# Six graph levels on one core: the update's first two iterations laid into the last iteration of the dense chain

## The chip, the core and the metric

The kernel runs on one core of one Trainium2 chip. The metric is device microseconds (us) of one execution. The engines are PE (TensorE, matrix products), DVE (VectorE), ACT (ScalarE), POOL (GpSimd, here mostly the issuer of indirect transfers) and SP (SyncE, here the issuer of the other transfers). Each engine takes its instructions in the order of its own queue; engines wait for each other by semaphores.

## The reference

25,000 edges join 100,000 nodes of 128 features; `dst` is sorted. Four graph layers follow one another, each with a residual and a layer norm over all nodes:

```
x = layernorm(x + L0(x))   # two rounds: h = x + segment_sum(norm * x[src], dst); layernorm; elu
x = layernorm(x + L1(x))   # segment_sum(relu(A x[src] + B edge_attr + A x[dst] + b), dst); relu
x = layernorm(x + L2(x))   # two SAGE rounds: x W_self + mean of neighbours W_neigh + b; relu between
x = layernorm(x + L3(x))   # segment_sum(x[src] * norm, dst)
```

Six rounds read neighbours and are the kernel's levels 0 to 5. Only nodes that some edge points to need a sum; every other node goes through the layers without one (the "dense" nodes), and so depends on no other node.

## The kernel before

**Levels.** A level reads 28 groups of 896 edges (7 tiles of 128): POOL gathers the source rows by indirect DMA into a ring, DVE weighs them, PE sums runs of equal destination within a tile (`gsum`, a product with a match matrix), the sums go to DRAM. Runs that cross tiles or groups are mended by a **carry**: `carry1` (PE, L1584) turns the tiles' end rows, `carry2` (DVE, L1590) keeps them, `carry3` (PE, L1598) adds up what reaches which tile, `carry4` (DVE, L1609 and L1612, five small operations) splits the result into three bf16 parts, `carry5` (SP, L1618) stores these in six DMAs. Then the **update** takes the 28 groups of destination rows, in 7 iterations of 4 groups (slots): SP loads the sums (L1701), the carry and its mask (L1706, L1707), the node rows (L1710) and at levels 1 and 4 a second set of rows (L1715); PE turns rows into place (`turn`, L1828) or spreads the carry (L1811), DVE adds the sums (`gather`, L1936), and the layer's own steps follow. Levels 0 to 4 store the new rows for the next level; level 5 scatters them to the output from POOL (L1795, 196 indirect DMAs behind DVE's last normalisation, L1947). At levels 3 and 4 POOL also reads 64 and 66 tables of information on the destinations (L1781), at level 2 another 66.

**The dense chain.** Dense nodes are worked on beside the edge work, since this needs no other node: `gather_beside_dense` (levels 0, 1, 3, 4, 5; level 2 has `relational_beside_dense`) runs the 28 edge groups and 4 or 5 iterations of 4 slots of the dense chain in one block. One slot is 896 nodes, taken through the whole network: transpose (`turn_x`, L282), centring products (L291), normalisations (DVE, L425 and L419), activations (ACT), a last transpose (`turn3`, L282), copy (`copy3`, L396), `hidden` (PE, L325), `relu` (ACT, L399), bias (L162) and `sage` (PE, L291), a residual (`add`, DVE L453), a square, a sum, a root and the last normalisation (`norm4`, L419), and a store (L483).

**Blocks.** Each level is a gather block and an update block. A block ends when all five engines have done their programs, SP having waited for every store; semaphores are then cleared and all engines pass a barrier (L197).

**What sets the order.** Not a scheduler: a plan gives each step a due number in thousandths of an iteration, the four slots are staggered by 250, and `staggered` walks through the plan on every engine, so that the order of each queue follows from the numbers. A step due after 1000 falls into the next tick, so the last tick of a chain of n iterations drains it: in it, only late steps of the last iteration are left. `Steps` counts the steps of a slot for the semaphores. PSUM has four places of 896 columns; in the gather block `Places` hands them out in turn to whatever PE does next, and PE waits until the last user of a place has been read. The four slots' buffers `buf` and the buffers `extra` are the same in the chain and in the update.

## Time and profile before

| | us |
|---|---|
| three runs | 4045.48, 4056.12, 4060.19 |
| their median | 4056.12 |
| the profiled execution, whole | 4054.86 |
| its span in the trace | 4053.2 |
| PE busy in the span | 3230.6 (80%) |
| DVE busy | 2817.3 (70%) |
| ACT busy | 2416.0 (60%) |
| POOL busy | 2331.1 (58%) |

The mean granted clock of TensorE was 0.92 of full speed. The first 858 us are work ahead of the levels (among it the dense chain of those nodes that edges read from, which stores the rows of every level); the six levels follow, and in the trace the update blocks of levels 0, 1, 3, 4 and 5 begin at about 1166, 1693, 2737, 3251 and 3771 us.

How to read the rows further down. A row of busy time by window has the stretch from the span's start, its length, then for PE, PE's weight loads (PEld), DVE, ACT and POOL the busy time with the number of instructions, the granted TensorE clock as a share of full speed, the busy share of the DMA engines, and GB/s. A row of the instructions in order of time has the start, the length, the engine, the line, the operation, what it writes and reads, the shape, the count if several are run together, and in brackets the idle time ahead of it and what ended that. "SPq" is SP issuing a DMA. L291 and L325 are lines of shared helpers, so the names of the tiles tell which step it is (`center` for a centring product, `w_use` for a product with weights).

### The profile page before, as it was taken

How to read it: one execution, taken by the hardware profiler on the slowest of the kernel's cores; microseconds unless marked ns; L12 is line 12 of the kernel's file. 1: busy time of each engine (PE TensorE's matmuls, PEld its weight loads, DVE VectorE, ACT ScalarE, POOL GpSimd, SP SyncE). 2: the span in 40 equal slices, each digit the busy share in tenths (PEclk: the TensorE clock that was granted, in tenths of full speed). 3: DMA queues.
4: the chain of work that ended last, by engine and by line, in shares of the span. 5: the costliest groups of instructions: out<-in, count | busy, mean ns of one | idle time of the engine just before them, and what ended most of it. 6: DMA issues, size and time to landing. Idle time of an engine off the chain costs nothing. (4 is left out here: it accounts for less than half of the span.)

```text
span 4053.2 us, 67802 instructions
## 1 busy us (share of the span) xinstructions
PE 3230.6 (80%) x24692; PEld 2877.2 (71%) x24692; DVE 2817.3 (70%) x3601; ACT 2416.0 (60%) x3788; POOL 2331.1 (58%) x2097
## 2 busy tenths in 40 slices
PE   5967899958878699687899669979799877898552
PEld 5956777747768688587798558866688776887452
DVE  6957788848867588587455768872288866888431
ACT  0036899837757588576465248864488734888210
POOL 5774677747733677022765637715377262773476
PEclk8978999979989899899899889999899988999766
DMA  2343677558766465474786865528556396553541
GB/s 70 100 148 102 206 248 253 210 179 286 268 224 239 160 194 178 146 254 169 229 258 213 276 222 179 191 100 272 197 178 197 105 338 244 180 189 126 175 152 53
DMA packets 310956, 780.76 MB, mean 193 GB/s; under 512 B 73823, under 2 KB 102705, under 8 KB 310712
## 3 DMA queue, kind: packets, MB, share of 16 engines
q1 hardware_dynamic: 245112, 667.11, 46.6%
q0 software_dynamic: 62720, 101.20, 10.5%
q10 hardware_dynamic: 2880, 9.18, 0.6%
q8 instruction: 156, 2.56, 0.3%
q14 instruction: 88, 0.72, 0.1%
HBM read 467.64 MB, written 312.10 MB: 192 GB/s over the span
## 5 line engine op out<-in xcount | busy, mean ns | idle before, releaser
L1307 POOL DMA_INDIRECT ring<-level,idx_lvl x784 | 866.0, 1105 | 454.0 <-issue 237.4
L425 DVE TENSOR_REDUCE small<-buf 128x7 f32<-128x896 f32 x560 | 602.6, 1082 | 368.6 <-ACT buf L358 335.3
L291 PEld LDWEIGHTS psum<-center,buf 128*128 128x128 f32 x5880 | 716.9, 200 | 154.7 <-issue 82.0
L291 PE MATMUL psum<-center,buf 128*128 128x128 f32 x5880 | 753.8, 286 | 91.5 <-ACT buf L353 72.4
L282 PE MATMUL psum<-ident,buf 128*128 128x128 f32 x4312 | 581.8, 282 | 246.2 <-DMA buf<-in_x_dram 88.6
L282 PEld LDWEIGHTS psum<-ident,buf 128*128 128x128 f32 x4312 | 492.2, 145 | 302.1 <-issue 104.4
L386 ACT ACTIVATE buf<-psum,cols 128x896 f32<-128x896 f32 x560 | 596.1, 1098 | 85.8 <-PE psum L282 85.7
L358 ACT ACTIVATE buf<-psum 128x896 f32<-128x896 f32 x420 | 383.4, 916 | 250.8 <-PE psum L291 249.2
L419 DVE TENSOR_TENSOR buf<-psum,small 128x896 f32<-128x896 f32 x448 | 479.7, 1082 | 36.7 <-ACT small L378 35.5
L1936 DVE TENSOR_TENSOR buf<-psum,extra 128x896 f32<-128x896 f32 x168 | 182.5, 1086 | 257.5 <-PE psum L1811 139.6
L1781 POOL DMA_INDIRECT info<-node,idx_node x196 | 187.0, 954 | 266.6 <-POOLq L197 207.8
L446 DVE SCALAR_TENSOR_TENSOR buf<-buf 128x896 f32<-128x896 f32 x252 | 270.8, 1087 | 85.7 <-ACT buf L386 84.6
L1828 PE MATMUL psum<-ident,buf 128*128 128x128 f32 x1764 | 234.8, 284 | 76.0 <-DMA buf<-level 31.6
L353 ACT COPY buf<-psum 128x896 f32<-128x896 f32 x140 | 126.7, 905 | 276.7 <-DMA extra<-in_x_dram,idx_src 199.7
L1821 PE MATMUL psum<-center,buf 128*128 128x128 f32 x1960 | 282.3, 303 | 4.8 <-POOL buf L1772 4.0
L1795 POOL DMA_INDIRECT out_dram<-buf,idx_out x196 | 192.7, 983 | 157.7 <-DVE buf L1947 98.5
L1299 POOL DMA_INDIRECT ring<-in_x_dram,idx_dst x196 | 216.5, 1105 | 106.3 <-issue 59.1
L1828 PEld LDWEIGHTS psum<-ident,buf 128*128 128x128 f32 x1764 | 208.1, 148 | 95.0 <-DMA buf<-level 30.3
L1811 PE MATMUL psum<-carry_in 128*128 128x128 bf16 x1176 | 105.1, 236 | 207.8 <-DVE buf L1936 95.4
L325 PE MATMUL psum<-buf,w_use 128*128 128x512 f32 (+1 forms) x560 | 249.0, 569 | 26.8 <-ACT buf L396 26.8
L1821 PEld LDWEIGHTS psum<-center,buf 128*128 128x128 f32 x1960 | 265.0, 216 | 5.2 <-POOL buf L1772 4.2
L1947 DVE TENSOR_TENSOR buf<-psum,small 128x896 f32<-128x896 f32 x140 | 149.8, 1085 | 158.9 <-DMA out_dram<-buf,idx_out 132.2
(207 smaller groups left out, 6279.4 us busy)
## 6 DMA issues: line engine op xcount, KB each, us to landing
level<-buf SPq DMA_DIRECT2D x280, 448.0 KB, 3.6
extra<-sums SPq DMA_DIRECT2D x168, 448.0 KB
buf<-level SPq DMA_DIRECT2D x168, 448.0 KB
sums<-extra SPq DMA_DIRECT2D x140, 448.0 KB, 6.2
buf<-in_x_dram SPq DMA_DIRECT2D x112, 448.0 KB, 5.4
out_dram<-buf SPq DMA_DIRECT2D x112, 448.0 KB, 2.5
extra<-match SPq DMA_DIRECT2D x105, 448.0 KB
ring<-match SPq DMA_DIRECT2D x35, 448.0 KB
```

The source lines that it names most:

```text
L282: mm = pe.transpose(ps(j)[:, t * P:(t + 1) * P], B(j, k)[:, t * P:(t + 1) * P], self.ident)
L291: mm = pe.matmul(ps(j)[:, at], B(j, k)[:, at], m, start=not bias, stop=not bias or last_of_bank(t))
L325: mm = pe.matmul(ps(j)[:, lo:hi], self.w_use[:, 2, :], B(j, 1)[:, lo:hi], start=True, stop=True)
L358: step(act.activation(B(j, 2), ps(j), ACT.Square))
L386: step(act.activation(B(j, o), ps(j), func, bias=self.cols[:, 2 + l:3 + l], scale=self.cols[:, l:l + 1]))
L419: return dve.tensor_tensor(wide(o), wide(rows), small[:, j, r, :].unsqueeze(2).to_broadcast([P, G, P]), ALU.mult)
L425: step(dve.tensor_reduce(small[:, j, 4 if last else 0, :], wide(B(j, 5 if last and not source else 2)), AX_X, ALU.add))
L446: step(dve.scalar_tensor_tensor(out=B(j, 4), in0=B(j, 2), scalar=1.0, in1=B(j, 3), op0=ALU.min, op1=ALU.add))
L1299: pool.indirect_dma_start(out=ring[:, 5 + n % 3, k * P:(k + 1) * P], out_offset=None, in_=env["x"], in_offset=bass.IndirectOffsetOnAxis(ap ...
L1307: pool.indirect_dma_start(out=rows[n % IN][:, k * P:(k + 1) * P], out_offset=None, in_=table, in_offset=bass.IndirectOffsetOnAxis(ap=idx_l ...
L1821: mm = pe.matmul(ps(j)[:, at], a[:, at], b, start=(n == 0 and not opened), stop=last and (not opened or last_of_bank(t)))
L1828: mm = pe.transpose(ps(j)[:, at], rows[:, at], I)
```

## The change

At levels 0, 1, 3, 4 and 5 the gather block and the update block become one block, `gather_then_update`, without the clearing and the barrier between them; level 2 keeps its two blocks. `update_rows` is split: `update_programs` returns the programs of each engine, and these are called by the small `update_rows` (level 2) or by the joined block. The arithmetic of a step is unchanged.

A new function `followed` writes each engine's order. The dense chain runs as before up to its last tick. The steps of that tick and those of the update's iterations 0 and 1 are then sorted into one list by numbers of one table: an update step stands at `start`, plus `turn` for iteration 1, plus `gap` (or `next_gap`) per slot, plus its due number by `scale`. From iteration 2 on the update loops as before.

```diff
+FOLLOW = {0: (848, 342, 80, 346, 87), 1: (1099, 497, 124, 500, 126), 3: (790, 341, 83, 359, 84),
+          4: (695, 434, 133, 585, 105), 5: (828, 418, 172, 640, 437)}
...
+def followed(engine, n0, plan0, body0, n1, plan1, body1, at, rolled=True):
+    start, scale, gap, turn, next_gap = at
...
+    events = [(t, 0, name, n0 - 1, j) for t, name, j, late in plan0.events if late]
+    for j in range(US):
+        events.append((start - 150 + gap * j, 1, "fetch", 0, j))
+    for it in range(2):
+        for t, name, j, late in plan1.events:
+            if it + late < 2:
+                begins = start + (it * turn + (next_gap if it else gap) * j)
+                events.append((begins + scale * plan1.due[name] // 1000, 1, name, it, j))
+    for _, part, name, it, j in sorted(events, key=lambda e: e[:2]):
+        (body1 if part else body0)(name, it, j)
```

`fetch` is a step of SP alone: before the first slot it waits for the carry's six stores to land and for the sums to have been stored, and at level 0 it first issues the two last stores of `dst_x` and waits for them; for every slot it waits until the chain's `turn_x` has read the slot's buffer and issues the update's first loads.

```diff
-            staggered(sp, N_IT, PLAN, body, rolled=False)
-            carry.finish(sp)
...
+            def update(_, name, it, j):
+                if name != "fetch":
+                    return u_sp(sp, name, it, j)
+                if j == 0:
+                    carry.finish(sp)
+                    if level == 0:
+                        for n in (NG - 2, NG - 1):
+                            keep(n)
+                        for b in range(3):
+                            sp.wait_ge(fetched_out[b], 16 * ((NG + 2 - b) // 3))
+                    for b in range(OUT):
+                        sp.wait_ge(sums_out[b], 16 * ((NG + OUT - 1 - b) // OUT))
+                after.row_free(sp, j)
+                u_begin(sp, j)
+            both(sp, body, update)
```

The update's engines now wait for what the barrier guaranteed: class `After` makes PE wait for the last reader of a PSUM place, DVE (or whoever writes a result) for the chain's last step of the slot, and POOL at level 5 for all dense stores before its first scatter. `Places` ties the place to the slot in the last tick, since the update has one place per slot.

```diff
+                    place = len(self.place) % US
+                    if tick == n:
+                        place = j if name in names else 0
```

On POOL the information reads of levels 3 and 4, which stood at the head of the update block, follow the last edge gather directly. The plans of levels 1, 3, 4 and 5, which were one, now differ in the carry's five due numbers and in nothing else, and level 0 has new ones too:

```diff
-    0: "carry1 1465 carry2 1542 carry3 1545 carry4 1617 carry5 1625 gask 193 weigh 318 gsum 362 gcopy 459 "
+    0: "carry1 1412 carry2 1452 carry3 1416 carry4 1468 carry5 1436 gask 193 weigh 318 gsum 362 gcopy 459 "
...
-    1: "carry1 1344 carry2 1454 carry3 1509 carry4 1612 carry5 1540 gask 266 weigh 295 gsum 399 gcopy 464 "
+    1: "carry1 1173 carry2 1212 carry3 1497 carry4 1636 carry5 1599 gask 266 weigh 295 gsum 399 gcopy 464 "
```

Levels 3, 4 and 5 have carry1 at 1183, 1182 and 1345 and carry5 at 1356, 1299 and 1368.

The lines of the new kernel have other numbers: L394 was L325 (`hidden`), L360 was L291, L228 was L162 (bias), L1695 and L1709 were L1584 and L1598 (carry1, carry3), L1901 was L1811, L1918 was L1828, L351 was L282, L552 was L483, L1729 was L1618, and L1798, L1803, L1804 and L1807 were L1701, L1706, L1707 and L1710.

PE at level 3, from `hidden` of slot 3 on. Before:

```order
L325 MATMUL psum<-buf,w_use 128x512
L325 MATMUL psum<-buf,w_use 128x384
L162 MATMUL psum<-bias,ones 128x512
L162 MATMUL psum<-bias,ones 128x384
L291 MATMUL psum<-w_use,buf 128x128 x7
L1214 UNCONDITIONAL_BRANCH
L1802 UNCONDITIONAL_BRANCH
L1811 MATMUL psum<-carry_in 128x128 x7
L1828 MATMUL psum<-ident,buf 128x128 x7
```

Now:

```order
L394 MATMUL psum<-buf,w_use 128x512
L394 MATMUL psum<-buf,w_use 128x384
L228 MATMUL psum<-bias,ones 128x512
L228 MATMUL psum<-bias,ones 128x384
L360 MATMUL psum<-w_use,buf 128x128 x7
L1901 MATMUL psum<-carry_in 128x128 x7
L1918 MATMUL psum<-ident,buf 128x128 x7
```

The end of the block and the begin of the next are gone between `sage` and the update's first product.

PE at level 0, from `hidden` of slot 2 to the last transpose of slot 3 (`center` with `ends_sb` is carry1, `extra` with `reach` is carry3). Before:

```order
L325 MATMUL psum<-buf,w_use 128x512
L325 MATMUL psum<-buf,w_use 128x384
L291 MATMUL psum<-center,buf 128x128 x7
L1584 MATMUL psum<-center,ends_sb 98x128 x4
L162 MATMUL psum<-bias,ones 128x512
L162 MATMUL psum<-bias,ones 128x384
L291 MATMUL psum<-w_use,buf 128x128 x7
L1598 MATMUL psum<-extra,reach 98x128 x8
L282 MATMUL psum<-ident,buf 128x128 x7
```

Now:

```order
L394 MATMUL psum<-buf,w_use 128x512
L394 MATMUL psum<-buf,w_use 128x384
L1695 MATMUL psum<-center,ends_sb 98x128 x4
L1709 MATMUL psum<-extra,reach 98x128 x8
L360 MATMUL psum<-center,buf 128x128 x7
L228 MATMUL psum<-bias,ones 128x512
L228 MATMUL psum<-bias,ones 128x384
L360 MATMUL psum<-w_use,buf 128x128 x7
L351 MATMUL psum<-ident,buf 128x128 x7
```

carry1 and carry3 moved ahead of slot 3's third centring product and stand one behind the other.

SP at level 5, from the carry's stores on. Before:

```order
L1618 DMA carry<-parts 98x2x128 x6
L483 DMA out_dram<-buf 128x896 x2
L1214 UNCONDITIONAL_BRANCH
L1697 UNCONDITIONAL_BRANCH
L1701 DMA extra<-sums 128x896
L1706 DMA carry_in<-carry 6x896
L1707 DMA carry_in<-ends_mask 6x896
L1710 DMA buf<-level 128x896
```

Now:

```order
L1729 DMA carry<-parts 98x2x128 x6
L552 DMA out_dram<-buf 128x896
L1798 DMA extra<-sums 128x896
L1803 DMA carry_in<-carry 6x896
L1804 DMA carry_in<-ends_mask 6x896
L1807 DMA buf<-level 128x896
L552 DMA out_dram<-buf 128x896
L1798 DMA extra<-sums 128x896
```

The first loads of slot 0 now stand ahead of a dense store instead of behind all of them.

## Rows read from the trace of the kernel before

**Rows 1.** Updates by window: stretch, length, PE, PEld, DVE, ACT, POOL, clock, DMA, GB/s

```profile
1166.00:1335.00 169.00, 131.59 (x1176) 124.60 (x1176) 104.13 (x112) 115.78 (x168) 58.46 (x28) 0.93 0.65 232
1693.00:1926.00 233.00, 177.97 (x1568) 166.50 (x1568) 170.79 (x168) 155.12 (x252) 58.43 (x28) 0.94 0.62 224
2737.00:2894.00 157.00, 145.26 (x812) 98.89 (x812) 30.57 (x28) 73.33 (x84) 60.44 (x64) 0.96 0.79 251
3251.00:3414.00 163.00, 138.94 (x1232) 129.82 (x1232) 118.79 (x112) 63.37 (x112) 64.24 (x66) 0.93 0.87 321
3771.00:4053.00 282.00, 125.81 (x784) 118.01 (x784) 86.90 (x84) 40.02 (x84) 192.71 (x196) 0.68 0.39 130
```

**Rows 2.** Windows across level 3's seam

```profile
2705.00:2737.00 32.00, 17.02 (x92) 12.86 (x92) 17.94 (x20) 10.84 (x18) 0.00 (x0) 0.74 0.19 68
2737.00:2753.00 16.00, 9.08 (x37) 5.68 (x38) 2.18 (x2) 0.91 (x1) 10.80 (x12) 0.57 0.86 288
2753.00:2774.00 21.00, 20.39 (x121) 13.99 (x119) 4.37 (x4) 10.34 (x12) 15.82 (x18) 1.00 0.82 244
```

**Rows 3.** Level 3's seam in order of time: start, length, engine, line, operation

```profile
2708.90 1.74 PE L325 MATMUL psum<-buf,w_use 128*128 128x512 f32 x4 [0.94 <-ACT buf L396]
...
2713.98 1.91 PE L1598 MATMUL psum<-extra,reach 98*98 98x128 f32 x16
...
2717.19 0.68 DVE L1609 CAST parts<-psum 98x512 bf16<-98x512 f32 x1
...
2717.90 3.16 SPq L1618 DMA_DIRECT2D carry<-parts  x6
...
2718.65 0.98 PE L282 MATMUL psum<-ident,buf 128*128 128x128 f32 x7 [2.76 <-DVE extra L1612]
...
2719.67 0.91 ACT L396 COPY buf<-psum 128x896 f32<-128x896 f32 x1 [1.42 <-PE psum L282]
...
2720.72 3.33 PE L325 MATMUL psum<-buf,w_use 128*128 128x512 f32 x4 [1.09 <-ACT buf L396]
...
2732.97 1.09 DVE L419 TENSOR_TENSOR buf<-buf,small 128x896 f32<-128x896 f32 x1 [0.61 <-ACT small L378]
...
2738.20 0.35 SPq L1701 DMA_DIRECT2D extra<-sums  x1
...
2741.95 0.93 PE L1811 MATMUL psum<-carry_in 128*128 128x128 bf16 x7 [12.82 <-DMA carry_in<-ends_mask]
```

**Rows 4.** The other four seams in order of time, levels 0, 1, 4, 5

```profile
1149.79 3.16 SPq L1618 DMA_DIRECT2D carry<-parts  x6
...
1161.33 1.06 SPq L1252 DMA_DIRECT2D dst_x<-ring  x2
...
1166.83 0.34 SPq L1701 DMA_DIRECT2D extra<-sums  x1
...
1172.99 1.76 PE L1828 MATMUL psum<-ident,buf 128*128 128x128 f32 x7 [17.07 <-DMA buf<-dst_x]
...
1673.95 3.16 SPq L1618 DMA_DIRECT2D carry<-parts  x6
...
1693.85 0.34 SPq L1701 DMA_DIRECT2D extra<-sums  x1
...
1700.41 1.75 PE L1828 MATMUL psum<-ident,buf 128*128 128x128 f32 x7 [15.23 <-DMA buf<-level]
...
3256.47 0.93 PE L1811 MATMUL psum<-carry_in 128*128 128x128 bf16 x7 [13.98 <-DMA carry_in<-ends_mask]
...
3760.31 3.19 PE L291 MATMUL psum<-w_use,buf 128*128 128x128 f32 x14
...
3777.98 1.76 PE L1828 MATMUL psum<-ident,buf 128*128 128x128 f32 x7 [14.48 <-DMA buf<-level]
...
3790.63 1.03 POOL L1795 DMA_INDIRECT out_dram<-buf,idx_out x1 [98.22 <-DVE buf L1947]
```

**Rows 5.** Starts of one line: count, min/median/max ns, first and last start

```profile
L1795 POOL DMA_INDIRECT out_dram<-buf,idx_out x196: 982/982/1027, 3790.6 to 4041.8; - x196
```

More of the change, by code:

```diff
@@ L152, in staggered, with tick @@
         tick(i)
+def followed(engine, n0, plan0, body0, n1, plan1, body1, at, rolled=True):
+    start, scale, gap, turn, next_gap = at
+    for i in range(n0):
+        for _, name, j, late in plan0.events:
+            if i - late >= 0:
+                body0(name, i - late, j)
+    events = [(t, 0, name, n0 - 1, j) for t, name, j, late in plan0.events if late]
[8 more added lines that the diff above has]
+        (body1 if part else body0)(name, it, j)
+    def tick(i):
+        for _, name, j, late in plan1.events:
+            it = i - 1 if late else i
+            if not (isinstance(it, int) and it >= n1):
+                body1(name, it, j)
+    head = 2
+    if rolled:
+        with engine.Fori(2, n1 - 1) as i:
+            tick(i)
+        head = n1 - 1
+    for i in range(head, n1 + 1):
+        tick(i)
 def last_of_bank(t):
@@ L1239, in wait_others, with both @@
                 chain.wait_read(pe, name, it, j)
+        after = After(chain, N_IT, places, wait_others)
+        U_PLAN, U_IT, (u_begin, u_sp, u_end), u_pool, pool_rest, u_pe, u_act, u_dve = update_programs(
+            nc, env, level, dst_tables, ctx, sem, after)
+        def both(engine, body, u_body):
+            followed(engine, N_IT, PLAN, body, U_IT, U_PLAN, lambda *step: u_body(engine, *step), FOLLOW[level])
         block = ctx.enter_context(nc.Block())
@@ new lines, in scalar, with body, step @@
+    def scalar():
+        affine = dict(bias=cols[:, 2 + level:3 + level], scale=cols[:, level:level + 1])
+        def body(act, name, it, j):
+            k = name[-1]
+            def step(ins):
+                ins.then_inc(act_s[j], 1)
+            if after and first(it) and name in ("copy_x", "rows_y"):
+                after.slot_stored(act, j)
+            if name == "copy_x":
+                act.wait_ge(pe_s[j], PE_.at(it, "turn_x"))
+                step(act.copy(B(j, 5 if level == 1 else 1), ps(j)))
+            elif name in ("square1", "square3"):
+                act.wait_ge(pe_s[j], PE_.at(it, "centre" + k))
+                step(act.activation(B(j, 2), ps(j), ACT.Square))
+            elif name == "square4":
+                act.wait_ge(dve_s[j], DVE_.at(it, "add"))
+                step(act.activation(B(j, 2), B(j, 4), ACT.Square))
+            elif name.startswith("root"):
+                act.wait_ge(dve_s[j], DVE_.at(it, "sum" + k))
+                step(act.activation(small[:, j, 1, :], small[:, j, 0, :], ACT.Ln, bias=eps_t[:, 0:1],
+                                    scale=1.0 / P))
+                act.wait_ge(act_s[j], ACT_.at(it, "log" + k))
+                step(act.activation(small[:, j, 2, :], small[:, j, 1, :], ACT.Exp, scale=-0.5))
+            elif name == "exp1":
+                act.wait_ge(pe_s[j], PE_.at(it, "turn1"))
+                step(act.activation(B(j, 2), ps(j), ACT.Exp, **affine))
+            elif name == "affine1":
+                step(act.activation(B(j, 3), ps(j), ACT.Relu, **affine))
+            elif name == "relu":
+                act.wait_ge(pe_s[j], PE_.at(it, "hidden"))
+                step(act.activation(B(j, 3), ps(j), ACT.Relu, bias=cols[:, 4:5]))
+            elif name in ("rows_y", "rows_h"):
+                act.wait_ge(pe_s[j], PE_.at(it, "turn_" + name[-1]))
+                wait(act, stored[j], STORES * it)
+                step(act.copy(B(j, 5), ps(j)))
+        return body
@@ L1690, in update_rows @@
-        idx_ready = sem("idx_ready")
-        STORES = 16 * G if level == 5 else 16
-        second = [ctx.enter_context(nc.sbuf_tensor(f"second{level}_{j}", [P, GW], F32)) for j in range(US)] \
-            if level in (1, 4) else None
+        PLAN, IT, (begin, sp_body, end), _, pool_rest, pe_body, act_body, dve_body = update_programs(
+            nc, env, level, dst_tables, ctx, sem)
         block = ctx.enter_context(nc.Block())
@@ L1802, in _ @@
+            staggered(sp, IT, PLAN, lambda *step: sp_body(sp, *step))
+            end(sp)
+        @block.gpsimd
+        def _(pool):
+            pool_rest(pool)
         @block.tensor
         def _(pe):
-            I, C = ident[:, :], center[:, :]
-            def carries(j, alone):
-                for t in range(G):
-                    at = slice(t * P, (t + 1) * P)
-                    mask, rows = carry_in[j][:, 1, at], carry_in[j][:, 0, at]
-                    mm = pe.matmul(ps(j)[:, at], rows if alone else mask, mask if alone else rows,
-                                   start=t in (0, BANK), stop=alone and last_of_bank(t))
-                return mm
@@ L1815, in each_tile @@
-            def each_tile(j, terms, opened=False):
-                for t in range(G):
-                    at = slice(t * P, (t + 1) * P)
-                    for n, (a, b) in enumerate(terms):
-                        last = n == len(terms) - 1
-                        mm = pe.matmul(ps(j)[:, at], a[:, at], b, start=(n == 0 and not opened),
-                                       stop=last and (not opened or last_of_bank(t)))
-                return mm
-            def turn(j, rows):
-                for t in range(G):
-                    at = slice(t * P, (t + 1) * P)
-                    mm = pe.transpose(ps(j)[:, at], rows[:, at], I)
-                return mm
```

512 lines of the change are left out of this document (260 added, 252 removed), and 27 rows, old and new, of tables (BESIDE_PLANS, UPDATE_PLANS).

## The prediction

> **What bounds the kernel now.** The profile was read in this order: busy time by block, busy time across one seam between a gather block and its update block, and then the instructions of the seams in order of time. In [rows 1] the reader is to see that four of the five updates are paced by PE (TensorE): at level 3 it is busy for 145.26 of 157 us, at level 4 for 138.94 of 163. The update of level 5 is not: there POOL issues 196 scatters back to back from 3790.6 to 4041.8 us [rows 5], 1.29 us each, and everything else waits for it. So an update that begins earlier ends earlier by as much, and the last one ends earlier by as much as its first scatter does. What the seam costs is in [rows 2]: in the last 32 us of the dense chain of level 3 PE is busy for 17.02, in the first 16 us of the update for 9.08, and only then is it full again (20.39 of 21). The instructions say why [rows 3]: the dense chain of slot 3 ends alone, one engine waiting for the other, until DVE's last multiplication at 2732.97 (to 2734.06); the first load of the update is issued at 2738.20, behind the barrier, and PE begins at 2741.95, when it has landed. All five seams that the change touches look like this one.
>
> **The change part by part.** Nothing is taken out of the arithmetic; what goes is one barrier at each of levels 0, 1, 3, 4 and 5, and what moves is the place of the update's first two iterations, the carry steps and the first loads. I price each seam by the new start of the update's first PE work (at level 5: of the first scatter), laid out by hand along the new order with durations from the rows.
>
> Level 3, in full. Ahead of the update PE now has carry1 and carry3 earlier, and slot 3's last transpose no longer waits for the carry in a shared PSUM place: before, it stood idle for 2.76 us until 2718.65 [rows 3]. Against that the carry's matmuls (1.91 us the longer part) and its five small DVE operations (the first 0.68 us at 2717.19, about 3 us together) now stand ahead of slot 3's steps, which costs slot 3 about 1 us in its third normalisation. Laid out, the transpose comes at 2717.2. From there the chain is copy 0.91, hidden 1.74, relu about as long as the copy, bias and sage some 2.2, with the hops some 7 us [rows 3]: sage ends at 2724.2, if TensorE stays at full rate. Before, hidden took 3.33 us at 2720.72 against 1.74 at 2708.90 [rows 3], and the last sage matmuls, at level 5, took 3.19 [rows 4]; the granted clock was 0.74 in that stretch [rows 2], after PE had been idle for 2.76 and 1.09 us. At the lower level, 1.2 GHz, the same chain ends 3.4 us later, at 2727.6. The loads are in time: the carry's six stores, issued from 2717.90 before, come at about 2711; SP then has the dense store of slot 1 in front of the first loads, which therefore go out at about 2717; by the old distance from load to PE (2738.20 to 2741.95, 3.75 us) the data are there at 2721. So PE's first update work moves from 2741.95 to between 2724.2 and 2727.6; I take 2725.5, nearer the full rate since fewer idle gaps lie ahead of it: 16.5 us gained, ends 13 and 19 (both stretched by about 1.3 us for errors of a layout by hand).
>
> The Trainium skill ("TensorE: Matmul & The Clock Gate", Part 1) calls the half rate the default state, which activity releases. By that rule the fuller queue would hold the full rate through the tails of levels 1, 3 and 5, each 3.4 us shorter than at the half rate, and the sum below would grow by some 7 us; the row at 2720.72 agrees that idle gaps came before the half rate.
>
> Level 4 has the same tail. Here the first carry matmul of the update stands between hidden and sage of slot 3 on PE, in a gap that is idle today, and the rest follows sage at about 3240. Before, PE began at 3256.47 [rows 4]: 16.5 us, ends 13 and 20.
>
> Level 1. The carry is not earlier here (carry4 and carry5 come even later in the plan), so its stores still go out from 1673.95 to 1677.1 [rows 4]. The first loads wait on SP for these to land, and behind the dense store of slot 2 at about 1679; I take 1679.5. From first load to first PE work it was 1693.85 to 1700.41, 6.6 us [rows 4], so PE starts at 1686: 14.5 us, ends 11 and 18. PE idles some 6 us in front of that.
>
> Level 0. PE now runs carry1 and carry3 back to back ahead of slot 3's third centring, and waits between them for DVE's copy. By hand this puts the end of slot 3's chain some 6 us later than now; the change loses here. The carry stores stay near 1149.79 [rows 4], and SP then sends the two last dst_x stores and must see them land before the first loads: from 1161.33 to 1166.83 that took 5.5 us with the barrier [rows 4], 4.5 without. Stores landed at 1154, loads at 1158.5, and 6.2 us from first load to first PE work (1166.83 to 1172.99) give 1164.7: 8.5 us, ends 5 and 12.
>
> Level 5 by its first scatter. PE's sage ended at 3763.5 (3760.31 and 3.19) [rows 4]; by the arithmetic of level 3 it ends at 3759.4 at full rate, 3.4 later at half. The first transpose follows. From it to the first scatter it was 3777.98 to 3790.63, 12.65 us [rows 4], of which some 2.8 were half rate. So the scatter comes between 3769.2 and 3775.5; the last dense store has to land before it, at about 3768. I take 3770.5: 20 us, ends 15 and 22.
>
> What I cost at nothing. The info gathers (64 and 66 on POOL, [rows 1]) now start when POOL's edge gathers end and lie beside the dense tail, where the DMA share was 0.19 against 0.86 in the update's first stretch [rows 2]; their cover is POOL's idle time, and without it they would merely stand where they stood. SP's waits for the update's second iteration now stand in front of the last dense stores and of the loads of slots 2 and 3; these are wanted 10 to 15 us after the first gather and stand 3 to 5 us behind it, so they hide behind the work of slots 0 and 1. If they came late, PE would idle by the lateness, once per seam; that is in the low ends. The PSUM place tied to the slot in the last tick costs about 1 us at level 0, where a transpose waits for an affine step, and is hidden behind DVE elsewhere; bounds 0 and 3 us a seam, in the ends too.
>
> The sum: 8.5 + 14.5 + 16.5 + 16.5 + 20 = 76 us. All low ends together give 57, all high ends 91. The profiled execution took 4054.86 us, so 4054.86 - 76 = 3979. That execution lies 1.3 us under the median of the runs, 4056.12, which changes nothing at this precision.
>
> **The rivals.** (a) Only the barrier goes. If the chain carry store, landing, load, landing set the start everywhere, or SP's queue did, the update would still begin after the dense chain, and only the step from the last DVE end to the first load would be saved: 2734.06 to 2738.20, 4.1 us at level 3 [rows 3], some 21 us for five seams: 4034. For it: at levels 0 and 1 this chain does set my start. Against it: at 3 and 4 the carry is ready before the tail ends.
>
> (b) The seam closes wholly. If no PE idle time were left, level 3 would save the idle part of the three stretches in [rows 2], 69 - 46.5 = 22.5 us, and five such seams some 115 us: 3940. Against it: slot 3's chain alternates between PE, ACT and DVE, and the update offers its PE work only from the end of sage on, save for one carry at level 4.
>
> (c) Slower: the loop of the update settles in another rhythm. Queues are in order; the first two iterations, laid by other offsets (FOLLOW) than the plan's, hand the loop over with another lag between PE, ACT and DVE and with loads later on SP, and if each iteration then waited for its loads, the four PE-paced updates would stretch. They last 169, 233, 157 and 163 us [rows 1], 722 together; from a stretch of 10.5% on (76 us) the kernel is slower than now, and at 14% it takes 4080. Against it: the loop's own order is the old one, and DMA has room in it (share 0.62 to 0.87), and at level 3 PE was full again 16 us into the update [rows 2].
>
> (d) The start moves but the clock and late loads eat it, by 4 to 5 us each at more seams than I allow: 4036 to 4060, no change that could be measured.
>
> **How the numbers follow.** My forecast with its ends, about 3960 to 4005, has 0.78; (a) has 0.08, (b) 0.07, (c) 0.04, (d) 0.03. The predicted time is 3979. The range goes from 3952, into (b), to 4016, short of (a): errors of hand-laid chains run the same way at all five seams, so the ends may add up. A measurement of this kernel tells about 0.5% from no change, 20 us. Faster by more than that: the forecast, (b) and most of (a), 0.91; within it: the rest of (a) and (d), 0.05; slower: (c), 0.04.
>
> **What would show it.** Right: no barrier rows between the last dense matmul and the first carry or transpose of the update at the five levels; at level 3 PE's first update work some 15 to 18 us after the old place of carry1, the first scatter about 7 us after the last sage matmul of level 5, scatters still at 1.29 us; the update loops at their old pace. The smallest gain should be at level 0, with PE idle in front of its first transpose waiting for the rows of dst_x. Wrong: first loads that wait on SP until the last dense store has gone (a), update loops with longer iterations (c), or hidden and sage of slot 3 slower than today.

## The result and the profile after

The changed kernel takes 3990.05 us (median of 4 runs, 3987.92 to 3994.87), the kernel before 4056.36 (4 runs, 4045.48 to 4060.19): a ratio of 0.984, 95% interval 0.9825 to 0.9854. The forecast was 3979 us in a range from 3952 to 4016, a gain of 76 us; the measured gain is 66. The profiled execution has a span of 3986.0 us against 4053.2. The work is the same; it only lies closer together, so that each share rises a little:

```profile
span 3986.0 us, 67720 instructions
PE 3217.3 (81%) x24692; PEld 2863.7 (72%) x24692; DVE 2817.5 (71%) x3601; ACT 2415.5 (61%) x3788; POOL 2343.2 (59%) x2097
```

The seam of level 3 by window, the stretches that answer to [rows 2] (there the block's barrier lay at 2737; here the update's first product starts at 2712.43):

```profile
2676.00:2708.00 32.00, 24.47 (x173) 20.34 (x173) 26.11 (x29) 19.74 (x31) 25.18 (x23) 0.97 0.33 100
2708.00:2724.00 16.00, 12.21 (x65) 7.45 (x64) 5.26 (x5) 5.12 (x8) 12.15 (x13) 0.85 0.79 261
2724.00:2744.00 20.00, 19.63 (x115) 13.22 (x113) 5.44 (x6) 8.73 (x12) 9.47 (x10) 1.00 0.87 290
```

The stretch in which PE is busy for 12.21 of 16 us holds the end of the dense chain and the first products of the update together; before, the two stretches with idle time lasted 48 us. The same seam, instruction by instruction, as in [rows 3]:

```profile
2697.51 3.16 SPq L1729 DMA_DIRECT2D carry<-parts  x6
...
2702.64 0.36 SPq L1798 DMA_DIRECT2D extra<-sums  x1
...
2705.99 3.32 PE L394 MATMUL psum<-buf,w_use 128*128 128x512 f32 x4 [1.82 <-ACT buf L465]
...
2710.88 1.72 PE L360 MATMUL psum<-w_use,buf 128*128 128x128 f32 x14
...
2712.43 0.55 PE L1901 MATMUL psum<-carry_in 128*128 128x128 bf16 x7
...
2713.12 1.09 DVE L2032 TENSOR_TENSOR buf<-psum,extra 128x896 f32<-128x896 f32 x1 [1.21 <-PE psum L1901]
...
2714.13 1.08 DVE L522 TENSOR_TENSOR buf<-psum,buf 128x896 f32<-128x896 f32 x1
```

The carry's stores go out at 2697.51 and the first loads at 2702.64, ahead of slot 3's last dense steps; PE goes from `sage` (2710.88) to the update's first product without a gap, and DVE's first gather (2713.12) stands ahead of slot 3's residual (2714.13).

**How the levels are compared.** A level is cut at two instructions: the first transpose of its dense chain (before, at level 3, 2383.81) and the first `hidden` (2433.94). From the one to the other is its start-up; from `hidden` to the next level's first transpose (2899.01; at level 5 to the end of the span) is the rest, 465.1 us here. Below, the rest in us, from one trace of each kernel; r1 to r8 are the experiments.

| | level 0 | 1 | 2 | 3 | 4 | 5 |
|---|---|---|---|---|---|---|
| before | 428.1 | 540.6 | 387.5 | 465.1 | 470.9 | 584.8 |
| r1, before again | 429.1 | 541.8 | 391.2 | 464.8 | 471.0 | 584.8 |
| changed | 425.9 | 533.1 | 389.5 | 449.5 | 454.0 | 569.1 |
| r2, changed again | 424.7 | 533.5 | 389.4 | 449.1 | 453.3 | 566.3 |
| r3, no barrier | 433.3 | 532.8 | 391.4 | 458.7 | 465.2 | 577.9 |
| r4, old carry | 427.5 | 529.4 | 389.6 | 450.4 | 456.1 | 570.0 |
| r5, loads | 418.7 | 529.9 | 390.9 | 447.6 | 453.4 | 568.7 |
| r6, filled | 419.8 | 532.5 | 389.2 | 448.8 | 452.9 | 566.9 |
| r7, reads late, places | 426.3 | 533.0 | 389.4 | 447.8 | 452.8 | 568.8 |
| r8, r5 and r6 mended | 421.0 | 525.9 | 390.0 | 446.0 | 451.9 | 565.3 |

Mean of the two rows of before less mean of the two of the changed kernel: 3.3, 7.9, -0.1, 15.7, 17.3 and 17.1 us, 61 in all. Of the 67 us between the first two spans 56 lie in these rests and 12 in the start-ups; of the 63 between the second two 66 lie in the rests, and the start-ups took 3 away. (The work ahead of the levels took up to 1 us more in the changed kernel's traces.)

### The profile page after: what moved, and what is told of

It reads as the page before. It is cut to its first block and busy times, and to the rows that moved or that the text cites. A ratio compares the mean times of both kernels' runs of the same rounds, so it can differ in the third digit from the quotient of the medians.

```text
span 3986.0 us, 67720 instructions
## 1 busy us (share of the span) xinstructions
PE 3217.3 (81%) x24692; PEld 2863.7 (72%) x24692; DVE 2817.5 (71%) x3601; ACT 2415.5 (61%) x3788; POOL 2343.2 (59%) x2097
## 5 line engine op out<-in xcount | busy, mean ns | idle before, releaser
L360 PEld LDWEIGHTS psum<-center,buf 128*128 128x128 f32 x5880 | 707.0, 197 | 151.0 <-issue 82.2
L360 PE MATMUL psum<-center,buf 128*128 128x128 f32 x5880 | 743.9, 283 | 88.5 <-ACT buf L422 72.3
L351 PE MATMUL psum<-ident,buf 128*128 128x128 f32 x4312 | 583.5, 283 | 252.0 <-DMA buf<-in_x_dram 92.8
L351 PEld LDWEIGHTS psum<-ident,buf 128*128 128x128 f32 x4312 | 494.9, 145 | 307.2 <-DVE buf L488 100.6
L488 DVE TENSOR_TENSOR buf<-psum,small 128x896 f32<-128x896 f32 x448 | 479.8, 1082 | 35.4 <-ACT small L447 34.1
L394 PE MATMUL psum<-buf,w_use 128*128 128x512 f32 (+1 forms) x560 | 251.3, 573 | 31.3 <-ACT buf L465 31.1
L1918 PE MATMUL psum<-ident,buf 128*128 128x128 f32 x1764 | 236.4, 285 | 38.2 <-ACT buf L2012 13.6
L1874 POOL DMA_INDIRECT info<-node,idx_node x196 | 201.1, 1026 | 104.7 <-issue 59.4
L360 PEld LDWEIGHTS psum<-w_use,buf 128*128 128x128 f32 x1960 | 241.2, 195 | 17.0 <-issue 0.8
L1918 PEld LDWEIGHTS psum<-ident,buf 128*128 128x128 f32 x1764 | 208.3, 148 | 57.7 <-issue 19.5
L1580 POOL DMA_INDIRECT buf<-level,idx_lvl x196 | 193.2, 986 | 93.2 <-issue 54.3
```

The costliest lines, as they stand in the source:

```text
L351: mm = pe.transpose(ps(j)[:, t * P:(t + 1) * P], B(j, k)[:, t * P:(t + 1) * P], self.ident)
L360: mm = pe.matmul(ps(j)[:, at], B(j, k)[:, at], m, start=not bias, stop=not bias or last_of_bank(t))
L394: mm = pe.matmul(ps(j)[:, lo:hi], self.w_use[:, 2, :], B(j, 1)[:, lo:hi], start=True, stop=True)
L488: return dve.tensor_tensor(wide(o), wide(rows), small[:, j, r, :].unsqueeze(2).to_broadcast([P, G, P]), ALU.mult)
L1918: mm = pe.transpose(ps(j)[:, at], rows[:, at], I)
```

## Experiments

**r1 and r2: both kernels once more.** No edit, one run each (4062.89 and 4000.31 us), for a second trace. Between the first two traces the start-ups of levels 1, 3 and 4 had shrunk from 49.4, 50.1 and 50.2 us to 45.3 each, in code that the change leaves alone.

> The kernel before, unchanged, for a second trace. In the two traces so far the dense chain of levels 1, 3 and 4 reaches its pace 4 to 5 us sooner in the changed kernel, and that of level 0 some 5 us later, in stretches where the order of work is the same in both. If that is chance (theory), this trace differs from the first one of before in the same stretches by some 1 to 5 us, up or down; if the change causes it (rival), this trace repeats the first within 0.5 us there.

> The changed kernel, unchanged, for a second trace. Theory (chance): the stretches from block start to the first hidden product of levels 0, 1, 3, 4 differ from the first trace by 1 to 5 us, and level 0 does not end its chain 14 us later than in before but some 6 us. Rival (caused by the change): the first trace is repeated within 0.5 us, level 0's last sage product again at about 1170.

Start-ups at levels 1, 3 and 4 were 45.3, 49.8 and 50.2 us in r1, and 48.0, 48.2 and 49.9 in r2: levels 1 (of before) and 1, 3 and 4 (of the changed kernel) moved by 3 to 5 us without a change (levels 3 and 4 of before did not), so the change is not needed for a difference of that size, and the first pair's is put down to chance. The granted clock goes with it; 20 to 40 us into level 3, before and in the first trace of the changed kernel:

```profile
2400.00:2410.00 10.00, 7.30 (x50) 6.93 (x50) 5.25 (x6) 5.45 (x9) 7.87 (x8) 0.84 0.47 145
2410.00:2420.00 10.00, 8.87 (x66) 8.54 (x64) 5.78 (x6) 6.21 (x9) 7.87 (x8) 0.86 0.65 222
```

```profile
2390.00:2400.00 10.00, 7.30 (x65) 6.93 (x64) 6.07 (x7) 6.48 (x10) 7.56 (x9) 1.00 0.60 210
2400.00:2410.00 10.00, 6.80 (x60) 6.43 (x59) 7.21 (x9) 6.30 (x11) 8.17 (x7) 1.00 0.60 193
```

At level 0 the expectation failed in one part: from first to last `hidden` it took 249.2 us in the changed kernel and 247.6 in r2, against 238.4 and 239.6 before, so most of that loss is the change's own.

**r3: only the barrier goes.** The update stands behind the whole dense chain, in its plan's order, with the carry numbers of before. The PSUM places stay tied to the slots as in the changed kernel.

```diff
-FOLLOW = {0: (848, 342, 80, 346, 87), 1: (1099, 497, 124, 500, 126), 3: (790, 341, 83, 359, 84),
-          4: (695, 434, 133, 585, 105), 5: (828, 418, 172, 640, 437)}
+FOLLOW = dict.fromkeys((0, 1, 3, 4, 5), (1150, 1000, 250, 1000, 250))
...
-        events.append((start - 150 + gap * j, 1, "fetch", 0, j))
+        events.append((start - 150 + j, 1, "fetch", 0, j))
```

> One block as in the changed kernel, but the whole update stands behind the dense chain on every engine, in its plan's own order, and the carry's due numbers are those of before: only the barrier is gone. Theory (the gain comes from the update's work started inside the tail): about 4 us a seam, some 20 us in all, near 4036. Rival (the barrier and the clearing cost all of it): near 3990.

4035.74 us beside 4052.57 for before, ratio 0.996 (0.9946 to 0.9974): with the barrier gone and the tied places 17 us of the 66 are there, and what the changed kernel has beyond that comes with the work of the update inside the tail. At levels 1, 3, 4 and 5 r3 gains 6 to 8 us each (table), at level 0 it loses 5. Level 3:

```profile
2718.36 0.96 PE L350 MATMUL psum<-ident,buf 128*128 128x128 f32 x7 [0.53 <-DVE buf L487]
...
2721.13 1.74 PE L393 MATMUL psum<-buf,w_use 128*128 128x512 f32 x4 [1.82 <-ACT buf L464]
...
2730.00 1.09 DVE L487 TENSOR_TENSOR buf<-buf,small 128x896 f32<-128x896 f32 x1 [0.61 <-ACT small L446]
...
2731.66 0.34 SPq L1797 DMA_DIRECT2D extra<-sums  x1
```

Not all of this is the barrier. From DVE's last dense multiplication to the first load it takes 0.6 us at levels 1, 3, 4 and 5, where it took 3.7 to 4.1 (4.8 instead of 6.0 at level 0): that is the barrier's share, by estimate some 15 us over the five seams. But slot 3's tail runs faster too: its last transpose waits 0.53 us in place of 2.76, `hidden` takes 1.74 us in place of 3.33, and `sage` ends 290.3 us after the level's first `hidden` at these four levels, where it ended 293.3 to 295.2 before. At level 0 it ends later (246.7 against 243.5 and 244.6).

**r4: the carry where it was.** The five due numbers of before at all five levels.

> The changed kernel with the carry's due numbers of before at all five levels; the rest as changed. Theory: level 0 gains about 5 us (its carry no longer stands ahead of slot 3's third centring, stores go out at about 1150 again), levels 3 and 4 lose 2 to 3 us each, since first loads wait for stores issued some 6 us later, level 5 loses 1 us, level 1 gains 0 to 2: about 3990, from 3984 to 3996. Rival (the earlier carry carries the gain): levels 3, 4 and 5 lose 6 us or more each, 4005 or above.

3995.15 us, ratio 0.9863 (0.9841 to 0.9885), as good as the changed kernel within the interval. By level (table): level 3 loses 1.1 us, level 4 2.4, level 5 2.3, level 1 gains 3.9 (twice what was expected), and level 0 does not gain the 5 us that were expected: it is 2.2 us slower than the mean of the two traces of the changed kernel. There the last `hidden` comes 5 to 7 us sooner (242.3 us after the first), but the first gather follows it after 15.0 us instead of 7.5, since PE now waits for the rows:

```profile
1164.88 1.72 PE L1918 MATMUL psum<-ident,buf 128*128 128x128 f32 x7 [8.15 <-DMA buf<-dst_x]
```

With the carry of before the loads set the update's start at level 0. In the changed kernel they do not: there PE comes straight from slot 3's `sage` (shown further down).

**r5: loads sooner at levels 0 and 1.** The carry of before at these two levels, the two last stores of `dst_x` ahead of the carry's stores, and the first slot's sums and rows ahead of the wait for the carry.

```diff
                 elif stage == "carry5" and is_last(it, N_IT):
+                    if level == 0:
+                        for n in (NG - 2, NG - 1):
+                            keep(n)
                     carry.store(sp)
...
+                early = j == 0 and level in (0, 1)
                 if j == 0:
-                    carry.finish(sp)
+                    if not early:
+                        carry.finish(sp)
                     if level == 0:
-                        for n in (NG - 2, NG - 1):
-                            keep(n)
...
-                u_begin(sp, j)
+                u_begin(sp, j, carry.finish if early else None)
...
+    lead = 400 if start == 1099 else 150
...
-        events.append((start - 150 + gap * j, 1, "fetch", 0, j))
+        events.append((start - lead + gap * j, 1, "fetch", 0, j))
```

> The changed kernel, at levels 0 and 1 alone: the carry's due numbers are those of before, the two last stores of dst_x stand ahead of the carry's stores, the first slot's sums and rows are loaded ahead of the wait for the carry to have landed, and at level 1 the first loads stand ahead of slot 2's dense store. Theory (at levels 0 and 1 the chain carry store, landing, load, landing sets the start of the update): the update begins some 4 us sooner at level 0 and 4 to 6 us sooner at level 1 than in r4, and the kernel takes some 3980. Rival (slot 3's dense chain sets it, the loads are only behind by chance): no sooner than in r4, within 1.5 us, 3990 or above.

3989.45 us, ratio 0.9833 (0.9805 to 0.9861): the total hardly moved, the two levels apart did. Level 0 takes 418.7 us, 8.8 less than in r4, and its first gather comes 8.9 us sooner after the first `hidden` (248.4 against 257.4), twice what was expected: with the carry of before the loads were the bound there. At level 1 PE begins 4.3 us sooner by the same zero (292.9 against 297.2), as expected, but the level takes 529.9 us, as in r4. A new wait has taken the place:

```profile
1681.42 0.93 PE L1926 MATMUL psum<-ident,buf 128*128 128x128 f32 x7
...
1685.43 1.09 DVE L489 TENSOR_TENSOR buf<-buf,small 128x896 f32<-128x896 f32 x1 [0.61 <-ACT small L448]
1686.43 1.08 DVE L2040 TENSOR_TENSOR buf<-psum,extra 128x896 f32<-128x896 f32 x1
...
1687.57 1.75 PE L1926 MATMUL psum<-ident,second 128*128 128x128 f32 x7 [5.23 <-DVE buf L2040]
```

PE has turned the rows by 1682.4, but DVE's first gather (L2040) stands behind slot 3's last normalisation (L489) in DVE's order, and PE idles for 5.23 us until it is done.

**r6: PE's idle time filled.** Products of the unit matrix in front of the last transpose, `hidden` and `sage` of slot 3; they write columns that nobody reads.

```diff
+                    if level != 1 and is_last(it, N_IT) and j == US - 1:
+                        fill(pe, FILL.get(stage, 0))
                     chain.pe(pe, stage, it, j)
+            FILL = {"turn3": 14, "hidden": 11, "sage": 0 if level == 4 else 7}
+
+            def fill(pe, count):
+                if count:
+                    wait_others(pe, "carry1", N_IT - 1, 0)
+                    after.place_free(pe, 0)
+                for _ in range(count):
+                    pe.matmul(psum[:, 0, GW:GW + P], env["ident"][:, :], env["ident"][:, :], start=True, stop=True)
```

> The changed kernel with products of the unit matrix laid into PE's idle time at the end of slot 3's dense chain, at levels 0, 3, 4 and 5: 14 ahead of its last transpose, 11 ahead of hidden, 7 ahead of sage (none there at level 4); they write to columns that nobody reads. Theory (hidden of slot 3 still takes 3.3 us because PE idles for 2.3 and 1.8 us ahead of it): hidden takes 1.7 us at levels 3, 4 and 5 and the last sage 1.7 instead of 3.2 at level 5, and the kernel gains 5 to 8 us: some 3984. Rival (something else lowers the clock there, or the products stand in the way of the chain): hidden stays at 3.3 us, or the chain ends no sooner, 3990 or above.

3985.81 us, ratio 0.9825 (0.9797 to 0.9853): not told apart from the changed kernel. The clock did what was expected: `hidden` of slot 3 takes 1.67 us at levels 0, 3, 4 and 5, the last `sage` of level 5 1.72. But the filling was too long:

```profile
3707.46 2.62 PE L1463 MATMUL psum<-ident 128*128 128x128 f32 x22
3707.76 0.89 ACT L465 COPY buf<-psum 128x896 f32<-128x896 f32 x1
...
3709.92 1.67 PE L394 MATMUL psum<-buf,w_use 128*128 128x512 f32 x4
...
3713.36 1.72 PE L360 MATMUL psum<-w_use,buf 128*128 128x128 f32 x14
```

The 11 products (22 passes) took 2.62 us and `hidden` began 1.27 us after ACT's copy had ended (3708.65). By the level's first `hidden` it began 1.1 us later than in the first trace of the changed kernel at levels 3, 4 and 5, which takes back most of the 1.65 us that it saved. Level 0 gained 5.5 us all the same; why it gained there and not at the others stays open.

**r7: POOL's reads late, PSUM places as before at level 0.**

```diff
                 staggered(pool, N_IT, PLAN, body, rolled=False)
+                if level < 5:
+                    after.slot_done(pool, US - 1)
                 pool_rest(pool)
...
-                    if tick == n:
+                    if tick == n and tied:
```

> Two edits at different levels, to be read level by level. At levels 3 and 4 POOL's reads of information wait for slot 3's last dense step, as they stood before: theory, no change there, within 0.5 us from block start less the start-up to block end (449.3 and 453.7); rival, their early start was part of the gain, and levels 3 and 4 lose 2 us or more each. At level 0 the PSUM places of the last tick are handed out in turn as before: theory, slot 2 of the last iteration loses 3 us less on its way to hidden (217 us after the first hidden, not 220), but level 0 as a whole gains under 1 us, since its update waits for loads; rival, level 0 gains those 3 us.

3990.59 us, ratio 0.9843 (0.9816 to 0.9871). Levels 3 and 4 take 447.8 and 452.8 us, no longer than with early reads. At level 0 the last `hidden` of the first and the second slot stand 13.5 us apart, as in both traces of before; in both of the changed kernel it is 16.2. That is not the tied places alone: in r5, r6 and r8, which are tied too, it is 14.5. In r6 PE idles for the same 2.03 us ahead of the first slot's bias as in the changed kernel, but the `sage` behind it takes 1.72 us and not 2.93 (granted clock 1.00 from 1126 to 1130 us, against 0.62 from 1128 to 1132). So the tied places cost 1.0 us there, and 2.7 where the clock falls as well. The second slot's `hidden` stands 219.6 us after the first of the level, not at the 217 that were expected, and the level as a whole does not gain (426.3).

**r8: r5 and r6 mended.** Both edits in one kernel; the start number of level 1 lets DVE's first gather go ahead of the last dense sum, and the filling is shorter. Against r5 and r6, with the rest of FOLLOW left out:

```diff
-FOLLOW = {... 1: (1099, 497, 124, 500, 126) ...}
+FOLLOW = {... 1: (820, 497, 124, 500, 126) ...}
...
-    lead = 400 if start == 1099 else 150
+    lead = 121 if start == 820 else 150
...
-            FILL = {"turn3": 14, "hidden": 11, "sage": 0 if level == 4 else 7}
+            FILL = {"turn3": 8, "hidden": 6, "sage": 0 if level == 4 else 4}
```

> r5 and r6 in one kernel, with two things mended that their traces showed. Level 1: in r5 PE began the update sooner, but DVE's first gather stood behind slot 3's last dense step in DVE's order; the update's start number at level 1 goes from 1099 to 820, so that it stands ahead of the last dense sum. Levels 0, 3, 4, 5: in r6 the filling products took 0.23 us each and held up hidden by 1.2 us; there are 8, 6 and 4 of them now. Theory (at level 1 DVE's order, and at levels 3 to 5 the half rate of slot 3's last products, each cost a few us): from first hidden to the level's end level 1 takes 526 or less (529.9 in r5, 533.3 as changed), level 3 447, level 4 452, level 5 564.5, level 0 416.5 (418.7 in r5), and the kernel some 3970. Rival (these are off the path): level 1 stays at 529 or above and levels 3 to 5 within 1 us of the changed kernel's 449.3, 453.7 and 567.7: 3982 or above.

3972.52 us (5 runs), ratio to before 0.980 (0.9787 to 0.9814), which lies wholly below the changed kernel's 0.9825 to 0.9854: faster than both kernels. Level 1 takes 525.9 us; its first gather now stands where it was meant to:

```profile
1670.39 0.96 PE L1937 MATMUL psum<-ident,buf 128*128 128x128 f32 x7 [1.70 <-DMA buf<-level]
...
1671.49 1.09 DVE L2051 TENSOR_TENSOR buf<-psum,extra 128x896 f32<-128x896 f32 x1 [1.66 <-PE psum L1937]
1672.49 1.08 DVE L495 TENSOR_REDUCE small<-buf 128x7 f32<-128x896 f32 x1
```

Levels 3, 4 and 5 take 446.0, 451.9 and 565.3 us, 3.3, 1.7 and 2.4 less than the mean of the changed kernel's two traces, near the numbers expected. Level 0 missed: 421.0 instead of 416.5, and 2.4 more than in r5, from which it differs there in the filling alone. Filling and old carry were combined there for the first time, and the trace shows the filling's first product waiting 1.60 us for a step of the carry on DVE (`extra`, L1738): slot 3's last `hidden` comes 243.4 us after the first, 240.0 in r5.

## Why the prediction was right, and where it was off

The mechanism was right and the sum 15 us too large: 76 us forecast, 61 measured by level (66 between the medians). The rival "only the barrier goes" was priced at 21 us; r3 measured 17, some of it from the faster tail. The update's loop kept its pace at level 3: from the first to the last of the 28 sums it takes 137.3 us in both first traces. At level 1 the 28 sums took 2.8 us longer, at level 4 2.9 us less (means of two traces each). In what follows, "the prediction's zero" lays the level's first `hidden` of another trace upon that of the first trace of before.

**Level 3: 16.5 forecast, 15.7 measured.** PE's first update product comes 292.4 us after the level's first `hidden` (2712.43 - 2420.06); before it was 308.0 (2741.95 - 2433.94). The step that failed is "I take 2725.5, nearer the full rate since fewer idle gaps lie ahead of it": ahead of slot 3's last transpose PE idled for 2.28 us (2.76 before) and ahead of `hidden` for 1.82 (1.09 before), no less in all, `hidden` took 3.32 us again, and only `sage` ran at 1.72. By the prediction's zero the product stands at 2726.3, within its ends, and 19.4 us after the old place of carry1 (2706.92), where the prediction's sign said 15 to 18.

**Level 4: 16.5 forecast, 17.3 measured.** The carry's product stands between `hidden` and `sage`, at 3205.73, and PE starts 16.3 us sooner after the first `hidden` (290.9 against 307.2). That the level's number hit is in part luck. "The rest follows sage at about 3240" was too early: the next update product is at 3209.61, 3244.0 by the prediction's zero, and the first gather comes 14.6 us sooner than before (means of two traces each). The loop made up for it, which was not forecast: from the first to the last sum it takes 131.8 and 131.5 us, where it took 134.5 and 134.6 before and 134.6 in r3. The eighth sum follows the seventh after 2.0 us, before after 5.1.

**Level 1: 14.5 forecast, 7.9 measured.** PE did idle in front of its first transpose, as said:

```profile
1672.02 3.16 SPq L1729 DMA_DIRECT2D carry<-parts  x6
...
1678.24 0.36 SPq L1798 DMA_DIRECT2D extra<-sums  x1
...
1684.12 1.73 PE L1918 MATMUL psum<-ident,buf 128*128 128x128 f32 x7 [5.77 <-DMA buf<-level]
...
1687.13 1.76 PE L1918 MATMUL psum<-ident,second 128*128 128x128 f32 x7 [1.28 <-DVE buf L2032]
```

It starts 12.0 us sooner by the same zero (298.4 us after the first `hidden` against 310.4), 2.5 less than forecast. The step that failed is "its stores still go out from 1673.95": by the prediction's zero (the first `hidden` is 4.3 us earlier in this trace) they go out at 1676.3, and the first load at 1682.5, not at the 1679.5 assumed. In r4, with the carry's numbers of before, the stores stand 283.9 us after the first `hidden` as before (284.0; 286.3 in the changed kernel), and the level is 3.9 us shorter.

The other miss is a term that the sum left out: the 28 sums take 199.5 and 199.6 us in the changed kernel against 195.8 and 197.7 before and 196.8 in r4. Most of it lies in the first three: 18.3 us in both traces of the changed kernel, 15.6 and 17.4 before, 15.5 in r4. It is not the dense tail that stands in the way there, as DVE's last dense step ended at 1683.28, ahead of the first sum (1685.99). TensorE stayed longer at the lower of its two clock levels, after the idle time of 5.77 us (15.23 before). From some 6 us after PE's start on, in the changed kernel (the granted clock is the third number from the end):

```profile
1690.00:1696.00 6.00, 5.46 (x28) 5.05 (x28) 0.41 (x1) 0.92 (x1) 0.00 (x0) 0.54 1.03 410
1696.00:1702.00 6.00, 4.21 (x26) 3.98 (x27) 2.77 (x3) 1.32 (x3) 0.00 (x0) 0.75 0.91 334
```

and before:

```profile
1706.00:1712.00 6.00, 4.63 (x28) 4.40 (x28) 1.08 (x2) 1.04 (x2) 0.00 (x0) 0.69 1.03 403
1712.00:1718.00 6.00, 4.69 (x42) 4.22 (x42) 2.23 (x4) 3.05 (x5) 0.00 (x0) 1.00 0.91 342
```

Slot 1's centring products take 3.25 us there, 1.78 in the first trace of before and in r4, 2.86 in r1. Why the clock came back later is not shown. The end of the level costs a further 1 us.

**Level 0: 8.5 forecast, 3.3 measured, the smallest gain as forecast.** Two steps failed: "the carry stores stay near 1149.79", and slot 3's chain "some 6 us later than now", which made the loads the bound of the sum:

```profile
1150.75 1.09 PE L1695 MATMUL psum<-center,ends_sb 128*98 128x128 f32 x8 [0.80 <-DVE ends_sb L1469]
...
1155.37 3.16 SPq L1729 DMA_DIRECT2D carry<-parts  x6
...
1159.73 0.86 SPq L1351 DMA_DIRECT2D dst_x<-ring  x2
...
1163.53 0.34 SPq L1798 DMA_DIRECT2D extra<-sums  x1
...
1163.60 3.18 PE L394 MATMUL psum<-buf,w_use 128*128 128x512 f32 x4 [1.09 <-ACT buf L465]
...
1168.35 1.72 PE L360 MATMUL psum<-w_use,buf 128*128 128x128 f32 x14
...
1169.91 0.93 PE L1918 MATMUL psum<-ident,buf 128*128 128x128 f32 x7
```

The stores come 5.6 us later in the trace (3.6 by the first `hidden`), and the first load at 1161.5 by the prediction's zero in place of 1158.5. But PE does not wait for the loads, against the sign that the prediction named: it goes from slot 3's `sage` to the update's first transpose without a gap. In r2 the rows had landed at 1173.71, 1.7 us ahead of that transpose (1175.43). The bound is slot 3's chain, and its term was mis-sized: `sage` ends 255.6 and 254.1 us after the first `hidden`, before 243.5 and 244.6, some 11 us later and not 6. Of these, 5 to 7 us come with the new place of the carry (the last `hidden` comes 247.6 to 249.2 us after the first, 242.3 in r4), and 1.0 to 2.7 with the places tied to slots (r7; priced at 1 us within bounds of 0 and 3). Part is the clock: this `hidden` takes 3.18 and 3.20 us, 1.74 before, and so is slower than it was, which the prediction had named as a sign of being wrong. PE starts 5.1 us sooner than before by the same zero, 3.2 us behind the forecast 1164.7 (which by its own figures is 8.3 us of gain, not 8.5).

A term not thought of is the level's end: from the last store to the next level's first load it takes 5.99 us, in both traces, where it was 4.05 and 4.04.

**Level 5: 20 forecast, 17.1 measured.** Two steps were too hopeful. The tail ran at half rate (`hidden` 3.32 us, `sage` 3.19; a bound of the forecast), and "the last dense store has to land before it, at about 3768" was too early: it was issued at 3717.64, 3769.0 by the prediction's zero.

```profile
3703.78 3.32 PE L394 MATMUL psum<-buf,w_use 128*128 128x512 f32 x4 [1.82 <-ACT buf L465]
...
3711.98 1.36 PE L1918 MATMUL psum<-ident,buf 128*128 128x128 f32 x7
...
3717.64 0.37 SPq L552 DMA_DIRECT2D out_dram<-buf  x1
...
3719.79 1.08 DVE L2043 TENSOR_TENSOR buf<-psum,small 128x896 f32<-128x896 f32 x1
...
3722.74 1.03 POOL L1886 DMA_INDIRECT out_dram<-buf,idx_out  x1 [81.72 <-issue]
```

The scatter starts 1.9 us after DVE's normalisation ended (3720.87) and 5.1 us after the last dense store was issued. Before, where no dense store was under way, it started 0.87 us after the normalisation. In r2, the same kernel, the normalisation ended at 3734.10 and the store landed at 3734.30 (3770.6 by the prediction's zero); the first scatter followed at 3735.33. In r6 and r8 the last dense store landed at 3724.80 and 3700.41, the first scatter followed at 3725.83 and 3701.43: this landing is what it waits for last, 1.02 or 1.03 us ahead of it each time. By the prediction's zero the scatter stands at 3774.1, within 3769.2 to 3775.5 (3771.7 in r2). It comes 10.5 us after the end of the last `sage`, where the prediction said about 7; the scatters kept their 1.29 us.

**The clock.** The prediction weighed the Trainium skill ("TensorE: Matmul & The Clock Gate", Part 1: the half rate is the default, activity releases it) at some 7 us for the tails of levels 1, 3 and 5. In the changed kernel `hidden` of slot 3 took 1.74 us at level 1, where PE had idled for 0.53 us ahead of the last transpose and 1.82 ahead of `hidden`, and 3.32 at levels 3, 4 and 5, where it had idled for 2.28 and 1.82: the queue there was no fuller than before. Where r6 closed the gaps, it took 1.67. By that rule this is what closing them should do, and the trace agrees. With r8's shorter filling it took 1.74 at levels 3, 4 and 5, and these gain 1.7 to 3.3 us each. The same gaps do not always bring the same clock: after 0.53 and 1.8 us of idle time `hidden` took 1.74 us at levels 1, 3, 4 and 5 in r3, but 2.95 and 2.85 at levels 1 and 4 in r4.

**What cost nothing, as said:** the early reads of POOL at levels 3 and 4 (r7), and SP's waits for the second iteration at levels 3 and 4, whose loops did not stretch.

## What to carry to other kernels

Where a barrier lies between two loops that are limited by latency at their ends, taking the barrier away is the smaller part (17 of 66 us at most here); the larger part comes from writing the next loop's first steps into the idle slots of the last one, on every queue. Price a seam by the first step that the next loop really waits for on each engine (a load, a queue's order, a store that must land, the end of the old loop's own chain), and do not take for granted that the clock holds: `hidden` at levels 3 and 5 and the first products of level 1's update ran at the lower level again. Compare kernels by stretches whose order is the same and repeat both: here a stretch that the change leaves alone differed by 5 us a level from one execution to the next.

## What the runs showed that was not expected

The start-up of levels 1, 3 and 4 takes 45.1 to 50.2 us in the same code, with the granted clock back at 1.00 in the windows above or at 0.84 and 0.86: after the block's start PE has idle gaps, and in these windows the clock was back at its full rate in one trace and not in the other. Why is not shown.

Clearing the joined block's semaphores takes 0.52 us of POOL's range clear at the end of levels 0 and 3, in place of 0.31 for the gather block and 0.24 for the update block. At level 0 all engines wait 2.1 us for POOL at the end of the joined block (SP is there at 1332.38, POOL's first event comes at 1334.44); before, POOL was not late. In that time POOL is in the DRAIN that ends its program, in the changed kernel (first row) for 9.61 us, to 1334.39, in the update block of before (second row) for 2.16:

```profile
L1306 POOLq DRAIN  x1: 9611/9611/9611, 1324.8 to 1324.8; - x1
L1681 POOLq DRAIN  x1: 2162/2162/2162, 1327.7 to 1327.7; - x1
```

It takes 9.61 us in r2, r3 and r4 as well, so it comes with the joined block and not with the order of the update's steps. What it waits for is not shown.

A 128 by 128 product of fp32 rows with the unit matrix took 0.24 us (11 in 2.62 us), a transpose of the same size 0.13 (7 in 0.93). By the second figure the 11 products of r6 would have taken 1.5 us, within the idle time of 1.82.
